# Placing butterflies, late loads and statistics in a fused attention and FFN kernel

### What does this kernel compute?

```python
def attn(x):                      # x: (4, 2048, 2048)
    x_conv = silu(causal_conv4(x) + conv_b)
    q, k, v = x @ Wq.T, x @ Wk.T, x @ Wv.T          # 16 heads of 128
    gate = sigmoid(x_conv @ gate_w.T + gate_b)
    kv = l2norm(k) * v
    S[t] = gamma * S[t - 1] + kv[t]                 # scan over the tokens
    y = (gate * S * l2norm(q)) @ Wo.T
    return layernorm(y) * ln_w + ln_b

def ffn(x):
    hidden = silu(x @ W1.T) * (x @ W3.T)            # (4, 2048, 8192)
    return fwht(hidden) @ W2.T                      # butterflies over 8192, / sqrt(8192)

x = x + attn(layernorm(x))
x = x + ffn(layernorm(x))
```

### Which lines change?

The butterflies are placed one to each of the 27 pairs, where before pair 3 had none and pair 24 had two. `L2[4]` and `L2[5]` wait for two products of the last W3 quad instead of all seven, `L2[6]` and `L2[7]` for six; the four returns of the parked chunks wait for one, four, seven and seven. TensorE takes a group's statistics two steps after VectorE's sums instead of one, with the rows and the applications of the norm a step later. In the statistics of the second half of the other tokens, three norm products come two chunks later.

```diff
-ROWS_AT = {15: 2, 22: 3}
+ROWS_AT = {16: 2, 23: 3}
...
-APPLY_AT.update({15: [(2, 0)], 16: [(2, 1)], 17: [(2, 2)], 18: [(2, 3)], 19: [(2, 4)], 20: [(2, 5)],
-                 21: [(2, 6), (2, 7)]})
-APPLY_AT.update({22 + p: [(3, p)] for p in range(8)})
+APPLY_AT.update({16: [(2, 0)], 17: [(2, 1)], 18: [(2, 2)], 19: [(2, 3)], 20: [(2, 4)], 21: [(2, 5)],
+                 22: [(2, 6), (2, 7)]})
+APPLY_AT.update({23 + p: [(3, p)] for p in range(8)})
...
-BF_AT = {0: [("a", 0)], 1: [("a", 1)], 2: [("a", 2)], 4: [("a", 3)]}
-for _b in range(4):
-    BF_AT[5 + _b] = [("b", 0, _b)]
-    BF_AT[13 + _b] = [("b", 1, _b)]
-    BF_AT[21 + _b] = [("b", 2, _b)]
-for _q in range(4):
-    BF_AT[9 + _q] = [("a", 4 + _q)]
-    BF_AT[17 + _q] = [("a", 8 + _q)]
-BF_AT[24].append(("a", 12))
-BF_AT[25] = [("a", 13)]
-BF_AT[26] = [("a", 14)]
+BF_AT = {k: [("a", k)] for k in range(4)}
+for _n in range(4):
+    BF_AT[4 + _n] = [("b", 0, _n)]
+    BF_AT[8 + _n] = [("a", 4 + _n)]
+    BF_AT[12 + _n] = [("b", 1, _n)]
+    BF_AT[16 + _n] = [("a", 8 + _n)]
+    BF_AT[20 + _n] = [("b", 2, _n)]
+BF_AT.update({24 + n: [("a", 12 + n)] for n in range(3)})
...
-                if hh in (3, 7, 11):
-                    dnorm(hh // 4)
+                if hh in (5, 9, 13):
+                    dnorm((5, 9, 13).index(hh))
...
-                if i - 1 in STAT_AT:
-                    quad_stat(*STAT_AT[i - 1])
+                if i - 2 in STAT_AT:
+                    quad_stat(*STAT_AT[i - 2])
...
                 if ld is L2[4]:
-                    E.wait_ge(S["sl"], 7 * NPAIR)
+                    E.wait_ge(S["sl"], 7 * NPAIR - 5)
+                if ld is L2[6]:
+                    E.wait_ge(S["sl"], 7 * NPAIR - 1)
                 load(ld)
...
-            E.wait_ge(S["sg"], 7 * NPAIR)
-            E.wait_ge(S["sl"], 7 * NPAIR)
             for q in range(4):
+                E.wait_ge(S["sl"], 7 * NPAIR - [6, 3, 0, 0][q])
                 r = slice(4 * q * NTOK, 4 * (q + 1) * NTOK)
                 E.dma_start(out=lnx[:, r], in_=d_h0[:, r]).then_inc(S[f"hr{q}"], 16)
```

### Where does the old version spend its time?

The page is one execution under the profiler, slowest core; times in us unless marked ns, Lnnn a source line. Parts: engine busy times, 40 slices in busy tenths (PEclk is TensorE's granted clock), DMA queues, the critical chain, the costliest instruction groups (busy, mean ns, idle before and its releaser), DMA issues.

```text
span 2162.6 us, 28995 instructions; the slowest of 8 cores (2155.2 to 2162.6 us)
## 1 busy us (share of the span) xinstructions
PE 2115.7 (98%) x9728; PEld 951.3 (44%) x9728; DVE 1346.4 (62%) x2127; ACT 687.3 (32%) x1080; POOL 179.7 (8%) x344
## 2 busy tenths in 40 slices
PE   6999999999999999999999999999999999999999
PEld 2444444444444444444444444444444444444444
DVE  4768866743332017743878888888888785444442
ACT  3355357664445435421223232233332100000000
POOL 2000000000000100111000000000000000000000
PEclk9999999999999999999999999999999999999999
DMA  9843444444444573689864474444444656555552
GB/s 153 218 70 68 79 71 77 72 75 76 71 78 71 93 120 57 120 134 148 200 118 83 79 166 87 80 88 87 78 86 76 143 107 138 115 116 117 117 115 61
DMA packets 61600, 222.18 MB, mean 103 GB/s; under 512 B 6416, under 2 KB 6544, under 8 KB 60432
## 3 DMA queue, kind: packets, MB, share of 16 engines
q0 software_dynamic: 48960, 178.28, 48.7%
q1 hardware_dynamic: 12496, 42.05, 5.9%
HBM read 377.59 MB, written 20.97 MB: 184 GB/s over the span
## 4 chain that ended last, share of the span: by engine, by line
PE 85%; DVE 8%; DMA 3%; issue 2%; ACT 1%; POOL 0%; DVEq 0%; ACTq 0%; POOLq 0%
PE ps L335 37%; PE ps L631 27%; PE ps L644 18%; DMA xcv<-wv 1%; DVE rc L723 1%; PE ps L582 1%; DMA xcv<-w 1%; DMA wring<-w 1%; DVE sc L769 0%; DVE rc L996 0%; DVE xcv L726 0%; PE ps L497 0%; PE ps L494 0%; DVE rc L997 0%; PE ps L454 0%
## 5 line engine op out<-in xcount | busy, mean ns | idle before, releaser
L335 PE MATMUL ps<-lnx,wring 128*128 128x512 bf16 x1536 | 343.1, 379 | 0.0
L335 PE MATMUL ps<-xcv,wring 128*128 128x512 bf16 x1152 | 253.7, 379 | 1.0 <-DVE xcv L726 0.8
L335 PEld LDWEIGHTS ps<-lnx,wring 128*128 128x128 bf16 x1536 | 150.3, 98 | 181.2
L335 PE MATMUL ps<-att,wring 128*128 128x512 bf16 x1024 | 229.6, 379 | 0.0
L644 PE MATMUL ps<-x_sb,wring 128*128 128x512 bf16 x960 | 217.3, 379 | 0.0
L631 PE MATMUL ps<-xcv,wring 128*128 128x512 bf16 x864 | 205.6, 381 | 5.2 <-ACT sc L1343 5.2
L1386 POOL DMA_DIRECT2D wring<-w x208 | 109.8, 530 | 1148.7 <-PE ps L631 612.4
L631 PE MATMUL ps<-xcv,lnx 128*128 128x512 bf16 x864 | 204.1, 379 | 0.0
L631 PE MATMUL ps<-lnx,wring 128*128 128x512 bf16 x864 | 204.1, 379 | 0.0
L335 PEld LDWEIGHTS ps<-xcv,wring 128*128 128x128 bf16 x1152 | 112.1, 98 | 136.6 <-issue 1.7
L335 PEld LDWEIGHTS ps<-att,wring 128*128 128x128 bf16 x1024 | 99.9, 98 | 120.3 <-issue 0.2
(11 more groups left out here) (195 smaller groups left out, 2507.7 us busy)
## 6 DMA issues: line engine op xcount, KB each, us to landing
wring<-w POOLq DMA_DIRECT2D x208, 512.0 KB, 6.6
wring<-wk POOLq DMA_DIRECT2D x28, 512.0 KB, 5.1
wring<-wv POOLq DMA_DIRECT2D x28, 512.0 KB, 5.3
x_sb<-x SPq DMA_DIRECT2D x2, 4096.0 KB, 25.7
wring<-wq POOLq DMA_DIRECT2D x16, 512.0 KB, 5.1
wring<-wg POOLq DMA_DIRECT2D x16, 512.0 KB, 5.0
wring<-wo POOLq DMA_DIRECT2D x16, 512.0 KB, 6.5
res<-x_sb SPq DMA_DIRECT2D x8, 1024.0 KB, 26.3
```

Of the source, the lines that this page charges most:

```text
L335: mm = E.matmul(bank(bk), wv[:, c * 128:(c + 1) * 128], rhs(c), start=(c == 0), stop=(c == NCH - 1), skip_group_check=True)
```

### How fast was the old version?

| | before |
|---|---|
| time, median of 3 | 2166.34 us (2164.77 to 2166.63) |
| the profiled execution's own time | 2164.12 us |
| its span, slowest core | 2162.6 us (cores 2155.2 to 2162.6) |
| TensorE (PE) busy | 2115.7 us, 98% |
| VectorE (DVE) busy | 1346.4 us, 62% |
| ScalarE (ACT) busy | 687.3 us, 32% |
| share of PE in the chain that ended last | 85% |
| share of DVE, of DMA in that chain | 8%, 3% |

### What did the forecast say?

The prediction took TensorE, busy for 98% of the span, to bound the kernel. Its terms, 4.5 + 6.4 + 3 - 0.2 = 13.7 us less, led to 2153 us, with 2149 to 2160 in 8 of 10 cases.

### Faster or slower?

New time over old: 0.9956, so close to no change.

| | before | after |
|---|---|---|
| time, median of 22 runs each, on one chip | 2165.48 us | 2154.83 us |
| ratio after to before | | 0.9956, 95% interval 0.9942 to 0.9969 |
| span of core 4, of core 5 (profiled execution) | 2162.6, 2158.1 us | 2147.7, 2151.9 us |
| TensorE waits on the folds into `xcv`, core 4 | 4.7 us | none |
| TensorE waits on the sums of squares, core 4 | 2.3 us | none |

The change is faster by 0.44%, between 0.31% and 0.58%; the medians differ by 10.65 us. In the profiled execution of the changed kernel cores 0 and 1 had a long stretch at a lower granted clock (0.89 from 60 to 310 us on core 0), so the timelines that follow are of cores 4 to 7, whose mean granted clock is as high as before (0.996 to 0.998).

The account below looks back on a forecast made before the run.

Parts of the forecast that it names:

- only standing time of TensorE counts, with the slow restart behind it: Whole kernel: TensorE is busy 98% of the span, so only its standstills and the slow restarts behind them can be won.
- The pair with two butterflies, 4.5 us: Pair loop, pair 24: one butterfly per pair removes a 3.02 us stall and its slow restart, 3.0 and 1.5 us.
- VectorE's spare time covers butterflies which wait for a chunk of their own pair: Pair loop: VectorE may stand some 2 us at the fourth, eighth and twelfth butterfly; its spare time should cover this.
- Both waits on the folds of weights go, 6.4 us: Entry into the last product: 4.7 us of waits and about 1.7 us of slow restart go, 6.4 us.
- The statistics, 3 us: Statistics: one more step of lag removes three waits on sums of squares, 2.3 us, with restarts about 3 us.
- 0.2 us for the later norm products: Second statistics: the later norms add perhaps 0.2 us.
- The way to the slower side: Pair loop: three butterflies each stall TensorE about 4.5 us; last product: crowding keeps folds late; about 2173 us, slower 0.03.
- cores that stall less would gain less: Whole kernel: the summed gain of 13.7 us would be a little less on cores with fewer stalls.

### Why was the prediction right, and where it was too large?

The measured outcome, 10.65 us less by the medians, has one main cause: TensorE, which works for 98% of the span, waits less in three places. With the new places of the butterflies alone the kernel took 5.2 us less, with the early loads and returns alone 3.7 us less, with the later statistics alone 2.3 us less; the sum is 11.2 us. The third of these is not clear of no change by its times alone (ratio 0.9947 to 1.0008); in the traces the stretch that it changes is 1.6 to 1.9 us shorter on seven cores.

- *That only standing time of TensorE counts, with the slow restart behind it,* held for the pair loop and the statistics. For the folds of weights it did not (below). The stretches that the change does not touch are the same in both traces (452.9 us for the main products, 283.6 us from there to the pair loop).
- *The pair with two butterflies, 4.5 us*: right. The pair loop went from 679.8 to 683.0 us on the eight cores to 677.6 to 678.1 us on the four cores read, and the butterflies alone gained 5.2 us by the medians.
- *That VectorE's spare time covers butterflies which wait for a chunk of their own pair*: right, and the wait was smaller than the 2 us feared: 0.72, 0.89 and 0.88 us, without any stall of TensorE in those pairs.
- *Both waits on the folds of weights go, 6.4 us* (4.7 us of waits and 1.7 us of a slow restart, read on core 4): the waits went, but the price was taken at the wrong place. The step that failed is the tacit one that TensorE, once past the folds, meets nothing else. In the kernel before it met VectorE's first residual add, 42 us of VectorE's work behind the fold of the second early weight unit, and waited for it on all eight cores, 0.4 to 2.2 us. So the slow restart was not there to be won: core 3, without it, stood 2.16 us at the add and core 4, with it, 0.48 us, and from the pair loop to the add both took the same, 63.1 and 63.2 us. What is won is how much sooner that fold begins behind the pair loop's last matmul. On core 4, where the unit landed in time, it began after 13.8 us in place of 21.3 us, and the stretch shrank by 7.3 us (63.2 to 55.9 us). On core 5, where VectorE waited 2.65 us for the unit, it began after 16.3 us in place of 18.5 us, and the stretch shrank by 2.2 us (60.5 to 58.3 us); TensorE waited 2.2 us for the add and ran at half clock for a while, 3.9 us in all. With the add moved ahead of one fold, all eight cores ran through this place without waiting for it and the kernel came to 13.6 us less than before.
- *The statistics, 3 us*: mis-sized. The three waits, 2.3 us and by the forecast about 3 us with their restarts, went, but 1.1 us came back some steps later: there VectorE comes late to the variance, ScalarE, in order, waits 3.9 us for it, and its cast of v, which the norm product needs, comes late with it. The head of the kernel became 1.8 us shorter, both in the full change and with the statistics alone.
- *0.2 us for the later norm products*: not seen apart; it lies inside the 1.8 us.
- *The way to the slower side*, crowding of early weight loads and returns so that the folds come no sooner: a late unit there was, VectorE waited 2.4 to 2.7 us for it on four of the eight cores, but no run shows that crowding made it late, and the folds came sooner all the same: the second began 13.8 to 16.4 us behind the pair loop's last matmul on the eight cores, 17.6 to 21.3 us before.

That the total came so near is luck in part. On core 4 the three places gave 1.8, 4.6 and 7.3 us where 2.8, 4.5 and 6.4 us were forecast; both sums are 13.7 us, but one term was too large and another too small. Core 4 was also the slowest core of the one profiled execution of the kernel before; its span shrank by 14.9 us, that of core 5 by only 6.2 us. Neither core stands for the kernel: each of the eight was the slowest in at least one of the 22 executions of the changed kernel. The forecast did say that cores that stall less would gain less.

### What carries over to other kernels?

When a wait is taken from the critical engine, follow the engine that caused it on to its next meeting with the critical one: the delay it still carries comes out there, and a slow restart in between may cost nothing. Read this on all cores, not on the slowest alone: here the wait on the residual add stood in the trace of before with 0.5 us on the slowest core and with 2.1 us or more on four others. A result that the critical engine waits for belongs ahead of work of the same engine that is needed only later; here moving one add ahead of one fold was worth about 3 us, by the gains over the kernel before of two kernels that were not timed side by side.

### What did the runs show of the hardware?

A stop of TensorE of two to three and a half microseconds can cost up to 1.7 us more in clock (24 matmuls in 6.86 us in place of 5.18 us behind a stop of 2.17 us, core 5 of the changed kernel), or nothing (16 matmuls in 3.61 us, at a granted clock of 1.00, behind a stop of 3.54 us, core 3 of the kernel before). The granted clock in stretches of two cores, first core 4 of the kernel before, where TensorE had stood for 3.02 us (stretch, us, PE busy, PEclk, DMA share, GB/s):

```profile
1651.20:1654.40 3.20, 3.15 (x8) 0.50 0.02 5
1655.00:1680.00 25.00, 25.00 (x118) 1.00 0.47 84
```

Then core 1 and core 4 of the kernel with the early loads alone, where TensorE had stood for 2.12 and 2.14 us (all engines' busy times, then PEclk, DMA share, GB/s):

```profile
1768.00:1771.50 3.50, 3.44 (x9) 1.25 (x10) 0.08 (x1) 0.00 (x0) 0.00 (x0) 0.56 1.03 146
```

```profile
1765.00:1768.50 3.50, 3.41 (x16) 1.58 (x17) 0.26 (x1) 0.00 (x0) 0.00 (x0) 1.00 0.98 147
```

0.50 of the full 2.4 GHz is the lower of its two levels, 1.2 GHz. Two waits that differ by 0.02 us had different ends: on core 1 the clock fell and eight matmuls took 3.27 us, on core 4 it did not and they took 1.89 us. So the price of a wait can't be read from its length alone, and part of the spread between cores is this. The Trainium skill, "TensorE: Matmul & The Clock Gate", section "What's actually happening", says that the monitor behind the clock is free-running and does not reset when a kernel starts. The two cores, 2.12 and 2.14 us with different ends, would fit that, but no run here shows it.
